# A Fourier-operator and mixer tower: mode products with another data layout, four weight buffers, pairwise statistics, rows turned by VectorE, and roots as exponentials

**Trace summary.** One profiled execution on the slowest core, in us unless ns is written; L12 is line 12 of the kernel. 1 busy time (PEld: TensorE's weight loads), 2 busy tenths in 40 slices (PEclk: granted clock), 3 DMA queues, 4 the chain that ended last, 5 costly groups with the idle time before them and its releaser, 6 DMA issues.

```text
span 7804.4 us, 327025 instructions
## 1 busy us (share of the span) xinstructions
PE 6405.6 (82%) x142381; PEld 4104.4 (53%) x142381; DVE 4871.4 (62%) x6972; ACT 4294.0 (55%) x4353; POOL 488.9 (6%) x271
## 2 busy tenths in 40 slices
PE   6799968888888788788888688888887999976766
PEld 4677733386666433586666333866664333334444
DVE  3377789914777799517777899147775222235555
ACT  2366655514777555216776555147776888853323
POOL 3300000041000000230000000410000000000000
PEclk8899999989999899999999999899999999988888
DMA  6677789898999899889999898989996333320000
GB/s 184 187 274 272 276 287 314 290 322 303 378 381 385 310 313 313 293 305 362 376 377 379 285 312 286 329 314 378 377 384 259 145 140 140 142 79 4 4 4 4
DMA packets 473101, 2042.36 MB, mean 262 GB/s; under 512 B 63568, under 2 KB 261072, under 8 KB 378832
## 3 DMA queue, kind: packets, MB, share of 16 engines
q1 hardware_dynamic: 472912, 2039.60, 72.3%
HBM read 1261.45 MB, written 775.95 MB: 261 GB/s over the span
## 4 chain that ended last, share of the span: by engine, by line
issue 65%; PE 19%; POOL 5%; DMA 5%; ACT 4%; DVE 2%; ACTq 0%; SPq 0%; POOLq 0%; DVEq 0%
PE ps L859 5%; DMA arena<-field 4%; POOL arena L650 3%; POOL arena L649 2%; PE ps L781 2%; PE ps L868 2%; ACT arena L1272 2%; ACT arena L1366 2%; PE ps L788 1%; DVE arena L1741 1%; PE ps L875 1%; PE ps L805 1%; ACT arena L1345 0%; PE ps L757 0%; PE ps L1122 0%
## 5 line engine op out<-in xcount | busy, mean ns | idle before, releaser
L1272 ACT ACTIVATE arena<-arena,norm 128x1024 f32<-128x1024 f32 x1024 | 1225.2, 1234 | 458.8 <-DMA arena<-field 458.2
L1345 ACT ACTIVATE arena<-ps,small 128x1024 f32<-128x1024 f32 x1024 | 1081.4, 1106 | 586.2 <-PE ps L788 530.0
L1681 DVE BATCH_NORM_STATS2 stats_ax<-arena 128x512 f32 (+1 forms) x2048 | 1263.4, 682 | 210.9 <-ACT arena L1345 210.8
L1279 ACT ACTIVATE arena<-arena,norm 128x1024 f32<-128x1024 f32 x784 | 909.5, 1232 | 703.5 <-DMA arena<-field 680.6
L788 PEld LDWEIGHTS ps<-cst,arena 32*64 32x64 f32 x65536 | 799.4, 134 | 453.5 <-issue 390.0
L781 PE MATMUL ps<-arena,pw 64*64 64x512 f32 x6144 | 817.4, 640 | 250.2 <-ACT arena L1345 244.0
L1614 DVE STREAM_TRANSPOSE arena<-arena 128x1024 f32<-128x1024 f32 x784 | 907.0, 1229 | 29.4 <-ACT arena L1279 29.4
L788 PE MATMUL ps<-cst,arena 32*64 32x64 f32 x65536 | 849.0, 236 | 44.4 <-issue 44.4
L673 PE MATMUL ps<-arena,cst 64*32 64x512 f32 x6272 | 598.6, 593 | 312.7 <-DVE arena L1628 312.7
L689 PE MATMUL ps<-arena,cst 32*32 32x256 f32 x25088 | 753.3, 380 | 39.7 <-issue 21.8
L757 PE MATMUL ps<-arena 128*128 128x128 f32 x3072 | 678.3, 389 | 127.9 <-POOL arena L650 65.1
(11 more groups left out here) (324 smaller groups left out, 6278.8 us busy)
## 6 DMA issues: line engine op xcount, KB each, us to landing
arena<-field SPq DMA_DIRECT2D x448, 2048.0 KB, 9.3
field<-arena SPq DMA_DIRECT2D x256, 2048.0 KB, 12.4
products<-arena SPq DMA_DIRECT2D x128, 1024.0 KB, 5.9
arena<-products SPq DMA_DIRECT2D x256, 512.0 KB, 12.7
spectra<-arena SPq DMA_DIRECT2D x192, 512.0 KB, 4.0
arena<-spectra SPq DMA_DIRECT2D x24, 4096.0 KB, 16.4
arena<-in_wr SPq DMA_DIRECT2D x64, 512.0 KB, 7.1
arena<-in_wi SPq DMA_DIRECT2D x64, 512.0 KB, 8.7
```

Of the source, the lines that this page charges most:

```text
L1272: act.activation(v, v, func, bias=norm[:, 1:2], scale=norm[:, 0:1]).then_inc(s_h.sem, 1)
L1279: act.activation(a_x[buf][:, cols], a_y[buf][:, cols], func, bias=norm[:, 1:2], scale=norm[:, 0:1]).then_inc(a_h.sem, 1)
L1345: act.activation(c_o[1 - buf][:, o:o + 2 * BANK], ps[:, bank:bank + 2, :].rearrange("p a b -> p (a b)"), ACT.Identity, bias=layer_bias).th ...
L1681: dve.bn_stats(stats[:, (p - 1) * 8 + n, :], c_o[1 - buf][:, n * BANK:(n + 1) * BANK]).then_inc(c_bn.sem, 1)
```

**Starting point.**

| | before |
| --- | --- |
| time, median of 3 (lowest to highest) | 7788.44 us (7787.14 to 7804.98) |
| profiled execution: its time, its span | 7806.27 us, 7804.4 us |
| TensorE matmul busy | 6405.6 us (82%) |
| VectorE busy | 4871.4 us (62%) |
| ScalarE busy | 4294.0 us (55%) |
| GpSimd busy | 488.9 us (6%) |
| moved by DMA over the span | 2042.36 MB, mean 262 GB/s |
| VectorE busy in 3705 to 3900 us, in stage c of layer 2 | 153.25 of 195 us |
| DMA share in the same stretch | 0.97 |
| one turn at the end, from its first product to the next turn's (6953.98 to 7164.99 us) | 211.0 us |

**Task.**

```python
h = jnp.einsum('bhwi,ic->bhwc', x, fc0_w) + fc0_b            # then channels first
for l in range(4):
    xf = jnp.fft.rfft2(h)                                    # (128, 64, 64, 33)
    top = jnp.einsum('bixy,ioxy->boxy', xf[:, :, :16, :16], w1)     # w1, w2 complex, (64, 64, 16, 16)
    bot = jnp.einsum('bixy,ioxy->boxy', xf[:, :, -16:, :16], w2)
    sc = jnp.fft.irfft2(of)                                  # of: top and bot, zeros elsewhere
    y = sc + jnp.einsum('bihw,oi->bohw', h, pw_w[l]) + pw_b[l]
    mean, var = y.mean(axis=(0, 2, 3)), y.var(axis=(0, 2, 3))       # over all images
    h = gelu(gamma * (y - mean) * rsqrt(var + 1e-5) + beta)
tokens = gelu(h @ fc1_w + fc1_b) @ fc2_w + fc2_b             # (128, 64, 64)
# attention: layer norm; r, k, v, w, a, g projections; kk = kk / max(norm(kk), 1e-12);
#            recurrence over 64 tokens; group norm; gate; output product; residual
# experts:   layer norm; shared MLP; softmax gate, two best of four experts; residual
```

**Patch.** It does six things:

1. Stage b of layers 1 to 3: spectra arrive in quarters (1 MB, 32 images) in the buffer `x_part`; VectorE and ScalarE each copy half of a quarter to `b_d`, with images innermost, so that the stationary operand of a product is contiguous.
2. Weights have four buffers in place of two. Two weight blocks are asked for at the start of stage a, the next two and the first quarters of spectra near its end.
3. Statistics: each pair's eight records are combined at once (`bn_aggr` to mean and variance), and at the layer's end only 64 pairs of numbers are combined. The GELU table is asked for right after the layer's square root.
4. Head: the first GELU works in two instructions of 2048 columns instead of four of 1024; VectorE turns 32 x 32 blocks from PSUM in place of a copy and four TensorE transposes; tokens of the first half of the pairs are sent early.
5. Turns: each square root and reciprocal becomes a logarithm and an exponential on ScalarE.
6. Turns: the first expert's products go before the gate's transpose.

```diff
@@ stage b, TensorE
-                        dv = b_d[v // 4].rearrange("p (b y x) -> p x y b", b=B, y=M2)
-                        wv = b_w[v // 2 % 2].rearrange("p (x r y o) -> p x y r o", x=2, r=2, o=C)[:, v % 2]
+                        dv = b_d[v // 4].rearrange("p (y x b) -> p x y b", b=B, y=M2)
+                        wv = b_w[v // 2].rearrange("p (x r y o) -> p x y r o", x=2, r=2, o=C)[:, v % 2]
@@ stage b, VectorE (ScalarE alike, with the other half)
+            def chunk_copy(turn, buf, q):
+                dve.wait_ge(*b_ld.of(turn, q % 2))
+                dve.tensor_copy(b_d[buf].rearrange("p (m q e b) -> p e q m b", q=4, e=2, b=16)[:, 0, q], 
+                                    x_part[:, 2048 * (q % 2):2048 * (q % 2) + 2048].rearrange("p (e b m) -> p e m b", e=2, b=16)[:, 0]).then_inc(z_ev.sem, 1)
...
-                    with dve.Fori(0, NX // 2) as j:
-                        for u in range(2):
-                            b_evac(xbase + 2 * j + u, u, 4 * u)
+                    for q in range(4):
+                        chunk_copy((layer - 1) * NX + q, 0, q)
+                    with dve.Fori(0, NX // 8 - 1) as j:
+                        for v in range(8):
+                            b_evac(xbase + 8 * j + v, v % 2, 4 * (v % 2))
+                            chunk_copy((layer - 1) * NX + 8 * j + v + 4, 1 - v // 4, v % 4)
@@ stage a and b, loads
+                    sp.wait_ge(*n_dve.at(layer))
+                    sp.sem_inc(sp_turns, 1)
+                    load_w(0, 0)
+                    load_w(1, 1)
...
+                    stored_by(NP // 2 - 1)
+                    load_chunk(0, 0)
+                    load_chunk(0, 1)
                     a_slot(NP - 3, 1, True)
                     a_slot(NP - 2, 0, False)
                     a_slot(NP - 1, 1, False)
                     a_slot(NP, 0, False)
...
-                load_w(0, 0)
                 if func is ACT.Gelu:
-                    for buf in range(2):
-                        sp.wait_ge(*a_st.of((layer - 1) * NP + NP - 2 + buf, buf))
-                        sp.sem_inc(sp_turns, 1)
-                    load_d(0, 0)
+                    load_w(2, 2)
+                    load_w(3, 3)
+                    stored_by(3 * NP // 4 - 1)
+                    load_chunk(0, 2)
+                    stored_by(NP - 1)
+                    load_chunk(0, 3)
+                    load_chunk(1, 0)
+                    load_chunk(1, 1)
@@ stage c, VectorE, after each pair's statistics
+                        dve.wait_ge(*c_bn.at(it - 1))
+                        dve.sem_inc(dve_waits, 1)
+                        dve.bn_aggr(spread_stats[:, 6:8], stats[:, 8 - 8 * buf:16 - 8 * buf, :].rearrange("p a b -> p (a b)")).then_inc(c_aggr.sem, 1)
+                        dve.wait_ge(*c_aggr.at(it - 1))
+                        dve.tensor_copy(pair_stats[:, at(p - 1)], spread_stats[:, 6:8].rearrange("p (o a) -> p o a", o=1)).then_inc(c_pair.sem, 1)
@@ end of a layer, VectorE
-                dve.bn_aggr(small[:, 0:2], stats[:, :, :].rearrange("p a b -> p (a b)")).then_inc(n_dve.sem, 1)
+                dve.wait_ge(*c_pair.at(base + NP - 1))
+                dve.bn_stats(spread_stats[:, 0:6], pair_stats[:, :, 0]).then_inc(n_sum.sem, 1)
+                dve.tensor_reduce(small[:, 9:10], pair_stats[:, :, 1], AX.X, ALU.add).then_inc(n_sum.sem, 1)
...
+                dve.bn_aggr(small[:, 0:2], spread_stats[:, 0:6]).then_inc(n_dve.sem, 1)
@@ end of a layer, ScalarE
+                act.activation(small[:, 11:12], eps[:, 0:1], ACT.Gelu).then_inc(n_table.sem, 1)
@@ head, ScalarE
-                    if nxt and 2 <= n < 6:
-                        gelus(a_ld, f_h, f_y[1 - buf], a_base(LAYERS) + it + 1, 1 - buf, ACT.Gelu, [n - 2])
+                    if nxt and n in (2, 4):
+                        halves(it + 1, 1 - buf, n // 2 - 1)
@@ head, TensorE
-                    if (prev and k < 2) or (cur and k > 1):
-                        t0, m = (it - 1, k + 2) if k < 2 else (it, k - 2)
-                        pe.wait_ge(*f_rowe.at(t0, m + 1))
-                        pe.wait_ge(*f_tok.at(t0, m))
-                        for r in range(4):
-                            mm = pe.transpose(ps[:, 7, 128 * r:128 * r + 128], f_r[m % 2][:, 128 * r:128 * r + 128], cs["ident"])
-                        mm.then_inc(f_turn.sem, 1)
@@ head, VectorE
-                        dve.tensor_copy(f_r[k % 2], ps[:, 6, :]).then_inc(f_rowe.sem, 1)
+                        dve.transpose(f_r[m % 2][:, :], ps[:, 6 + m % 2, :]).then_inc(f_rowe.sem, 1)
@@ turns, ScalarE and VectorE (one of four places)
-                    act.activation(t["sd"], ps[:, 4 * l + 1, :], ACT.Sqrt, bias=eps[:, 0:1]).then_inc(*mark("sd1", l))
+                    act.activation(t["sd"], ps[:, 4 * l + 1, :], ACT.Ln, bias=eps[:, 0:1]).then_inc(*mark("ln1", l))
+                for l in range(2):
+                    t = tiles[l]
+                    act.wait_ge(*step("ln1", turn, l))
+                    act.activation(t["rstd"], t["sd"], ACT.Exp, scale=-0.5).then_inc(*mark("rs1", l))
...
-                    dve.reciprocal(t["rstd"], t["sd"]).then_inc(*mark("rstd1", l))
```

More of the change, by code:

```diff
@@ L168, in of @@
     def of(self, turn, buf):
-        return self.sems[buf], turn * (8 * self.dmas) + (self.credit + 16 * self.dmas - 8 * self.dmas * buf)
+        share = 16 * self.dmas // len(self.sems)
+        return self.sems[buf], turn * share + (self.credit + 16 * self.dmas - share * buf)
 def build(nc, B, ins, consts, out, spectra, products, field, x_spectra):
@@ L315, in build @@
         c_st = dma_sem("c_st", 1, 32)
+        c_aggr = sem("c_aggr", 1)
+        c_pair = sem("c_pair", 1)
+        n_sum = sem("n_sum", 3)
         n_dve = sem("n_dve", 6)
@@ L456, in _ @@
             x_quarters = x_spectra.rearrange("k r i (g b) m -> k g (r i) (b m)", g=4)
+            chunks = spectra.rearrange("k p (q b) m -> k q p (b m)", q=4)
             def load_x(k, buf):
@@ L605, in _ @@
             loads += [(vecs[:, :], ins["vecs"]), (gbs[:, :], ins["gb"].partition_broadcast(128))]
-            for dst, src in loads:
-                sp.dma_start(dst, src).then_inc(s_weights.sem, 16)
             raised.append(16 * len(loads))
[L610 to L615, removed]
+            for part in range(4):
+                load_fields(5 * part, 5 * part + 5)
+                for dst, src in loads[part::4]:
+                    sp.dma_start(dst, src).then_inc(s_weights.sem, 16)
+            load_fields(20, 26)
+            send_tokens(0)
+            load_fields(26, NP // 2 - 1)
+            send_tokens(1)
             out_v = out.rearrange("(a g c b) t d -> a g (b t) c d", a=2, c=GROUP // 2, b=2)
@@ L957, in _ @@
                     mm.then_inc(*mark('decay_sum', l))
-                for l in range(2):
-                    t = tiles[l]
-                    pe.wait_ge(*step("kk_sq", turn, l))
-                    pe.matmul(ps[:, 4 * l + 1, :], cs['half_sum'], t["kk_square"], start=True, stop=True).then_inc(*mark("kk_sum", l))
                 for l in range(2):
@@ L982, in _ @@
                     t = tiles[l]
-                    pe.wait_ge(*step("kk_norm", turn, l))
+                    pe.wait_ge(*step("kk_floor", turn, l))
                     pe.sem_inc(pe_waits, 1)
@@ L1155, in _ @@
                     t = tiles[l]
-                    pe.wait_ge(*step("tgate", turn, l))
-                    pe.transpose(ps[0:32, 4 * l + 2, 0:128], gates[:, l, 20, :], cs['ident']).then_inc(*mark('gate_turn', l))
-                for l in range(2):
-                    t = tiles[l]
                     hp = HALF[0]
@@ L1172, in _ @@
                     t = tiles[l]
+                    pe.wait_ge(*step("tgate", turn, l))
+                    pe.transpose(ps[0:32, 4 * l + 2, 0:128], gates[:, l, 20, :], cs['ident']).then_inc(*mark('gate_turn', l))
+                for l in range(2):
+                    t = tiles[l]
+                    pe.wait_ge(*step("gate_rows", turn, l))
                     for c in range(4):
@@ L1406, in _ @@
                     act.activation(t["w_hidden"], ps[:, 4 * l + 3, :], ACT.Tanh).then_inc(*mark("tw", l))
+                for l in range(2):
+                    t = tiles[l]
+                    act.wait_ge(*step("k0", turn, l))
+                    act.activation(t["kk_square"], t["k"], ACT.Square, scale=vec['k_k']).then_inc(*mark("kk_sq", l))
                 for l in range(2):
@@ L1497, in _ @@
                     act.wait_ge(*step("var2", turn, l))
-                    act.activation(t["o_sd"], ps[:, 4 * l + 3, :], ACT.Sqrt, bias=gn_eps[:, 0:1]).then_inc(*mark("sd2", l))
+                    act.activation(t["o_sd"], ps[:, 4 * l + 3, :], ACT.Ln, bias=gn_eps[:, 0:1]).then_inc(*mark("ln2", l))
+                for l in range(2):
+                    t = tiles[l]
+                    act.wait_ge(*step("ln2", turn, l))
+                    act.activation(t["o_rstd"], t["o_sd"], ACT.Exp, scale=-0.5).then_inc(*mark("rs2", l))
```

(34 more changed lines are left out.)

256 lines of the change are left out of this document (138 added, 118 removed).

**Predicted.** Each stage was given its own limit: DMA in stage b, ScalarE in the changed head. 7788 - 110 - 30 - 95 - 50 + 20 - 85 = 7438, so 7440 us, 7340 to 7550 in 8 of 10 cases.

**After the run.**

| | before | after |
| --- | --- | --- |
| time, median of 4 (lowest to highest) | 7794.3 us (7787.14 to 7804.98) | 7523.07 us (7516.94 to 7529.57) |
| span of the profiled execution | 7804.4 us | 7523.2 us |
| TensorE matmul busy | 6405.6 us (82%) | 5966.5 us (79%) |
| VectorE busy | 4871.4 us (62%) | 5038.2 us (67%) |
| ScalarE busy | 4294.0 us (55%) | 4478.9 us (60%) |

The account below looks back on a forecast made before the run.

Parts of the forecast that it names:

- Statistics: End of each layer: 14 us on the path, four times, become a few small steps; 50 us less.
- 20 us price: Stages c: combining each pair's statistics and the added copy mostly hide in VectorE's slack; 20 us added.
- Turns: Four turns: reciprocals become ScalarE steps, about 17 us a turn, and some 4 from the experts' order; 85 us less.
- Head: Head: without transposes TensorE needs 11.6 us a pair, ScalarE limits at about 13.2 instead of 14.7; 95 us less over 64 pairs.
- Stage b: Layers 1 to 3: DMA already busy, so only TensorE's idle time can be taken away; 110 us less.
- faster products: Stage b, layers 1 to 3: contiguous operands bring a row from 7.1 towards 4.6 us of TensorE; given nothing.
- idle time of TensorE: Stage b, layers 1 to 3: early loads and two more buffers take 110 of 127.9 us of waits for GpSimd and first spectra.
- 30 us more in layer 0: Layer 0: early loads and two more buffers take away 30 of TensorE's 33.4 us of idle time.
- DMA time of 8 us: Stage b: a row moves 2.62 MB, 8 us at 329 GB/s, with DMA already 0.96 to 1.03 busy.

**Why the prediction was right, and where it was off.**

**What made the kernel 3.5% faster.** No single item: four separate parts of the path lost 54 to 82 us each. The turns lost 82 us; with square roots and reciprocals put back alone the kernel took 7577.8 us in place of 7523.1 us, so the roots are 55 of them. Stage b, the products of the modes, lost 78 us in three layers; with only the strided operand put back the kernel took 7569.0 us, so the layout is 46 of them, or 56 by the length of the stage (240.0 us for 221.4). The head lost 78 us; with its first GELU in four instructions again, spread as before, the kernel took 7579.1 us, so on top of the transposes that left TensorE, ScalarE's fewer and longer instructions and their place are 56. The end of each layer, with the statistics, lost 54 us in all, by the trace alone. Stage a and the start of stage b gave 25 us back.

**Statistics: right.** The forecast was 50 us for the 14 us instruction and a 20 us price for combining pair by pair. The trace shows 54 us gained, and stages c with the statistics behind them 57 us shorter in all, so the added work (138 us of VectorE's time) was hidden; the 20 us were too many.

**Turns: right.** Forecast 85 us, measured 82. The step was that two reciprocals of 3.32 us in each of four places become two ScalarE steps and perhaps a table load. From root to product it is 3.24 us in place of 7.20 us, table load included, which makes 15.8 us a turn if all of it counts; the run with the reciprocals back says 14.6 us.

**Head: size nearly right, reason half wrong.** The forecast was 95 us, because the transposes leave TensorE and ScalarE becomes the limit at 13.2 us a pair; measured are 78 us and 13.5 us a pair. The step that failed is that the transposes' leaving alone brings that limit, with nothing counted for how ScalarE's GELU is cut and placed. Without the transposes, but with the GELU in four spread instructions as before, the head took 924.0 us in place of 944.7 us: 21 us, or 14.4 us a pair. The two parts do not simply add up: TensorE was busy 14.2 us of a pair's 14.7 us before, so with the transposes kept the head could hardly have fallen below 64 x 14.2 = 910 us (an estimate from these busy times; no run tried it), and 43 of the 78 us needed their leaving. Both engines have idle time in every pair (ScalarE is busy 175.6 of 195 us, TensorE 171.1), and each waits for the other: in the whole head TensorE 105 us for ScalarE, ScalarE 88 us for TensorE. It fits that ScalarE is the limit where it has its extra work, and TensorE in the rest of the pair. Length counts where ScalarE is the limit: one instruction of 2048 columns in place of two of 1024 at the same place saved 33.5 us. With the GELU in four instructions, two behind each other at each of these two places, the head took 900.6 us, and with the four spread one by one 924.0 us. TensorE's granted clock over the head was 1.00 in the first and 0.97 in the second, and its busy time for the same 4088 records 760 and 792 us. How much of those 23 us is the clock and how much the order was not tried, and the 21 us above hold the lower clock too, for it was 1.00 in the head before.

**Stage b: the term that was wrong.** The forecast gave nothing for faster products, because DMA was already 0.96 to 1.03 busy, and 110 us for idle time of TensorE that early loads and more buffers would take away, with 30 us more in layer 0. It was the other way round. In the kernel before, 1024 product records a layer at 0.22 us are 226 of stage b's 247 us: TensorE was the limit. The sum even had the number (7.1 us a row) and set a DMA time of 8 us above it, taken from the rate that the stage happened to run at. Over 32 rows that makes 256 us, more than the 247 us that the stage took. That rate was not a bound. In stage c of the same trace DMA moved 376 GB/s at a share of 0.97, though with other transfers (stretch, length, busy time of TensorE, its weight loads, VectorE, ScalarE and GpSimd, granted clock, DMA share, GB/s):

```profile
3705.00:3900.00 195.00, 171.67 (x5700) 116.42 (x5704) 153.25 (x254) 138.23 (x126) 0.00 (x0) 0.96 0.97 376
```

Stage b moved 312 GB/s in the mean before, 309 with only the operand's layout put back (240.0 us a layer), and 333 in the changed kernel (221.4 us). With half of the stores left out the share in a stretch of it still read 1.02, at 310 GB/s. So the busy share of DMA said that transfers were under way at all times, not that no more could be moved. Now the bytes do matter, in part: 22% fewer of them took 10% off the stage.

That the sum still came out inside its range is in part luck. Of the 140 us forecast for idle time, 57 us came (78 in stage b and 4 in layer 0, less 25 for stage a and the start of stage b), and the layout, forecast at nothing, accounts for 46 to 56 of these. Early loads and more buffers, with what they cost beside the stage, returned 11 us at the most.

Contiguous stationary operands brought a weight load from 312 to 192 ns and a matmul record from 382 to 275 ns (medians). The Trainium skill (TensorE: Matmul & The Clock Gate, LDWEIGHTS (loading the stationary operand)) gives a weight load as its columns over 1.2, in ns, an estimate of 107 ns for 128 columns; that formula has no term for the operand's stride. Here neither load is that short, and the 120 ns between the two come with the stride; the measurement stands.

**Idle time that only changed its name.** TensorE's 127.9 us of waits for weights and spectra ahead of the products of layers 1 to 3 became 336.5 us of waits for the copies. In layer 0 its 31.9 us of waits for GpSimd are gone, but waits for the small spectra of the input rose from 22.9 to 53.3 us, and the stages up to c gained 3.5 us of the 30 forecast. Four weight buffers were worth 6 us a layer in stage b and 6 us in layer 0, against two; yet the kernel with two took 7504.5 us, 19 us less than with four, mostly for the reason that follows.

**Early loads that paid and were spent again.** Without the early loads, and with the third and fourth weight block asked for behind the first four quarters of the spectra, the kernel took 7522.4 us, the same. They could shorten the gap ahead of stage b, but the change asks for two further weight blocks, 2 MB, ahead of the last quarters of the spectra: the gap was 21.5 us before and is 24.9 us. With those two blocks asked for behind the quarters it is 14.5 us in each layer, and the kernel takes 7497.4 us (7485.3 to 7505.6). Against the kernel without early loads, where the gap is 29.8 us, that is 25 us: so much the early loads are worth once nothing stands ahead of the quarters. Stage a pays 5 us a layer for the early loads. Part of the longer gap is that VectorE's two copies take 5.3 us next to GpSimd's work on the weights, where with the weights behind they take 1.27 us each. The Trainium skill (SBUF — State Buffer, SBUF: two separate sides) says that some VectorE operations and GpSimd hold their common port for a whole instruction, one blocking the other. The trace agrees: GpSimd's instructions go from 1.89 to 2.68 us at the same moments.

**The sum.** 350 us were forecast, and the spans of the two profiled executions differ by 281. Stage b and layer 0 fell 83 us short (57 us for 140: 78 + 4, less the 25 that stage a and the gap cost), the head 17 and the turns 3; the statistics gave 27 us more than their net forecast of 30, and the passage from the head to the turns 8 that were not counted. So the gain is 69 us short. The time came out 83 us above the forecast because that one also started from a median of 7788 us, and not from the span of 7804.

**What to carry to other kernels.**

Compare a stage's length with each engine's own work in it before naming its limit. Here TensorE was busy 226 of 247 us and was the limit, while a DMA share near 1 at the rate of the moment was not. Idle time of an engine is worth only what remains after the next releaser has its turn, so ask what ends the wait if this releaser comes sooner. An early load is placed in a queue: what is asked for just ahead of the transfer that is needed first takes the gain back.

**What the runs showed of the hardware.**

- In stage b a float32 weight load of 128 x 128 takes 192 ns from a contiguous operand and 312 ns from one with a step of 64 elements between images; the matmul record takes 275 and 382 ns (medians).
- Copies from SBUF to SBUF that turn the order of 128 x 1024 float32 elements cost more than plain ones: 1992 for 1050 ns on ScalarE, and 1816 for 689 ns on VectorE (medians, GpSimd's interference included; the shortest are 995 and 651 ns).
- Two GELUs of 1024 columns from SBUF, back to back, keep ScalarE 2.27 us until the next instruction starts, one of 2048 columns 1.99 us.
- Combining statistics costs 372 ns for 48 elements and 14011 ns for 3072: taken pair by pair it left the path.
- The busy share of DMA read 0.97 at 376 GB/s, 1.02 at 310 GB/s and 1.03 at 343 and at 365 GB/s in four stretches.
